# Two tiles, instead of one, get their turned copies of the embeddings from TensorE; gathers run in two groups

## What was changed

Tile 1 also gets its copies by matmuls; `turns` and `x32` are 128 rows high, with zeros in rows 32 to 127, and `x32` lies in the space of `zps`. For both tiles one more matmul turns the fields by 16, so that `za_early` needs no loads. 14 gathers are issued first, then GpSimd waits until ScalarE has made all 8 copies, then 10 more, and after that one gather in each of eight places, where it was two a tile. The column of biases (`cols`) is loaded first on ScalarE's queue. The first set of pairs is handled at tile 1, not 2, and its loads stand one tile earlier on SyncE's queue. In tile 1 ScalarE's and VectorE's orders change, and of tile 0 on TensorE too.

```diff
-SET_AT = (2, 8)
+SET_AT = (1, 8)
-EARLY_GATHERS = 12          # tiles
-EARLY_WRITES = 8
+FIRST_GATHERS = 14          # gathers
+EARLY_GATHERS = 24
+EARLY_WRITES = 9
-        x32 = sb("x32", [FIELDS, N])
-        turns = sb("turns", [FIELDS, 1 + UNIT, P])
+        turns = sb("turns", [P, UNIT + 2, P])
+        xt = sb("xt", [FIELDS, SPREAD, N])
+        za_early = sb("za_early", [FIELDS, SPREAD, N])
+        x32 = zps[:, 0:SPREAD, :].bitcast(F32)
...
# GpSimd
-            for t in range(EARLY_GATHERS):
-                for g in range(GATHERS):
-                    gather(t, g)
-            pool.wait_ge(alone_made, ALONE_EARLY)
+            for n in range(FIRST_GATHERS):
+                gather(n)
+            pool.wait_ge(x_copied, UNIT * SPREAD)
+            for n in range(FIRST_GATHERS, EARLY_GATHERS):
+                gather(n)
             low1(FIRST, 0)
-            gather(EARLY_GATHERS, 0)
+            gather_late(0)
             low1(0, 0)
-            gather(EARLY_GATHERS, 1)
             products_alone_late()
+            gather_late(1)
             low1(2, 0)
             for t in range(1, TILES):
+                low1(0, t)
                 if t in SET_AT:
                     products_set(SET_AT.index(t))
-                low1(0, t)
-                if t + EARLY_GATHERS < TILES:
-                    gather(t + EARLY_GATHERS, 0)
+                gather_late(t + 1)
+                if t < LAST:
+                    low1(1, t)
                 if t in SET_AT:
                     low_set(SET_AT.index(t))
-                if t < LAST:
-                    low1(1, t)
-                if t + EARLY_GATHERS < TILES:
-                    gather(t + EARLY_GATHERS, 1)
                 if t < LAST:
                     low1(2, t)
...
# SyncE
             sp.wait_ge(gathered[0], 16 * GATHERS)
-            load_x32(sp, 0)
+            sp.wait_ge(zeros_made, 2)
+            load_x32(sp, 0, 0)
...
+            for g in range(GATHERS):
+                load_x32(sp, 1, g)
...
-            load_alone(sp, 0)
             load_x(sp, 0, [1])
-            sp.wait_ge(x_written[1], 32)
-            load_other(sp, 1)
-            load_alone(sp, 1)
-            load_x(sp, 1, [0])
...
# ScalarE
-            act.dma_start(turns[:], spreads).then_inc(spreads_in, 16)
+            act.dma_start(cols[:], columns).then_inc(cols_in, 16)
+            act.wait_ge(zeros_made, 1)
+            act.dma_start(turns[0:FIELDS, :, :], spreads).then_inc(spreads_in, 16)
...
             act.dma_start(w1p[:], w1_blocks[:, 0, :, :]).then_inc(w1p_in, 16)
-            act.dma_start(cols[:], columns).then_inc(cols_in, 16)
...
             hidden_out(0, 0)
-            place_other(1)
+            copy_spread(1, 0)
+            copy_spread(1, 1)
             direct_out(0)
+            copy_spread(1, 2)
+            copy_spread(1, 3)
+            copy_turned(1)
+            act.wait_ge(x_copied, UNIT * SPREAD)
             hidden_out(0, 1)
...
             for t in range(1, TILES):
                 round1(0, t)
-                if t in SET_AT:
-                    round_set(SET_AT.index(t))
                 round1(1, t)
                 round_mixed(t)
                 if t + 2 < TILES:
                     place_other(t + 2)
                 round1(2, t)
+                if t in SET_AT:
+                    round_set(SET_AT.index(t))
...
# VectorE
+            nc.vector.memset(turns[:], 0.0).then_inc(zeros_made, 1)
+            nc.vector.memset(x32, 0.0).then_inc(zeros_made, 1)
...
             products_plain(0)
-            products0(1)
+            products_mixed(0)
+            products0_start(1)
             products_alone(1)
             sum_direct(0)
-            products_mixed(0)
             products1(FIRST, 0)
...
# TensorE
+            def spread_x(t):
+                pe.wait_ge(x32_in[t], GATHERS * 16)
+                if t:
+                    pe.wait_ge(z0_made, UNIT * t)
+                    pe.wait_ge(alone_made, t)
+                nc.tensor.matmul(other[:], turns[:, 0, :], x32[:, t, :], start=True, stop=True).then_inc(other_ready, 1)
                 for j in range(UNIT):
+                    if t:
+                        pe.wait_ge(x_copied, (2, 4, 5, 6)[j])
+                    nc.tensor.matmul(spread[t][j], turns[:, 1 + j, :], x32[:, t, :], start=True, stop=True).then_inc(x_spread, 1)
+                pe.wait_ge(x_copied, (1, 7)[t])
+                nc.tensor.matmul(turned[t], turns[:, 1 + UNIT, 0:FIELDS], x32[:, t, :], start=True, stop=True).then_inc(t_spread, 1)
...
             layer0(0)
+            spread_x(1)
             pe.wait_ge(w1p_in, 16)
             layer1_plain(0)
             layer0(1)
+            pe.wait_ge(w1m_low, 1)
+            mixed_highs(0)
             pe.wait_ge(w1_low, 1)
             layer1_high(FIRST, 0)
-            pe.wait_ge(w1m_low, 1)
-            mixed_highs(0)
             mixed_lows(0)
-            layer1_low(FIRST, 0)
             pe.wait_ge(w1_low, 2)
             layer1_high(0, 0)
+            layer1_low(FIRST, 0)
             layer1_high(2, 0)
             layer1_low(0, 0)
```

More of the change, by code:

```diff
@@ L52 @@
 PAIR_TILES = 2
+SPREAD = 2
 ALONE = 2 * PAIR_TILES
-ALONE_EARLY = 2
 SETS = ((2, 3, 4), (5, 6, 7))
-SET_AT = (2, 8)
+SET_AT = (1, 8)
 PAIR_ROWS = HALF * PAIR_TILES
 STACK = 3 * PAIR_ROWS
-EARLY_GATHERS = 12
-EARLY_WRITES = 8
+FIRST_GATHERS = 14
+EARLY_GATHERS = 24
+EARLY_WRITES = 9
 KIND_ALONE = UNIT
@@ L75, in build @@
     assert FIELDS * 2 == HID == DIM and HALF * SPT == P and TILES % PAIR_TILES == 0
-    assert M1 == 2 * LEFTS and M2 == 2 and LOW <= P and TILES > EARLY_GATHERS > EARLY_WRITES
+    assert M1 == 2 * LEFTS and M2 == 2 and LOW <= P and GATHERS * TILES > EARLY_GATHERS > FIRST_GATHERS
     x_dram = nc.dram_tensor("x_rows", (TILES, X_ROWS, N), F32, kind="Internal").ap()
@@ L99, in build @@
         z0 = sb("z0", [P, UNIT, N])
-        za = sb("za", [P, 2, N])
+        za = sb("za", [PAIR_TILES * FIELDS, N])
+        za_early = sb("za_early", [FIELDS, SPREAD, N])
         zq = sb("zq", [P, N])
@@ L146, in build @@
         left = topA[:, 0:LEFTS, :]
-        spread = [y1[:, 0, :], y1[:, 1, :]] + [topA[:, LEFTS + m, :] for m in range(2)]
+        spread = [[y1[:, 0, :], y1[:, 1, :], topA[:, LEFTS, :], topA[:, LEFTS + 1, :]],
+                  [y1[:, 1, :], topA[:, 1, :], y1[:, 1, :], topA[:, 1, :]]]
+        turned = [y1[0:FIELDS, 0, :], y1[0:FIELDS, 1, :]]
         zm = topA[:, LEFTS:LEFTS + MIXED, :]
@@ L167, in build @@
         spreads_in = sem("spreads_in")
-        x32_in = sem("x32_in")
+        x32_in = [sem(f"x32_in{t}") for t in range(SPREAD)]
+        zeros_made = sem("zeros_made")
+        t_spread = sem("t_spread")
+        t_copied = sem("t_copied")
         x_spread = sem("x_spread")
@@ L237, in first_loads @@
         def first_loads(t):
-            return (t // X_SLOTS + (1 if t % X_SLOTS else 0)) * X_LOADS
+            return (t // X_SLOTS + (1 if t % X_SLOTS >= SPREAD else 0)) * X_LOADS
         def second_loads(t):
@@ L253, in load_x, with load_x32 @@
                         src).then_inc((x_second_in if h else x_first_in)[s], 16)
-        def load_x32(eng, g):
+        def load_x32(eng, t, g):
             mine = slice(HALF * g, HALF * (g + 1))
-            eng.dma_start(x32[mine, :].rearrange("f (s d) -> f s d", d=DIM), rows[:, 0, g, :]).then_inc(x32_in, 16)
+            eng.dma_start(x32[mine, t, :].rearrange("f (s d) -> f s d", d=DIM), rows[:, t, g, :]).then_inc(x32_in[t], 16)
         def other_loads(t):
-            return (t // OTHER_SLOTS + t % OTHER_SLOTS) * OTHER_LOADS
+            return t // OTHER_SLOTS * OTHER_LOADS
         def load_alone(eng, t):
-            g = FIELDS * t
+            g = FIELDS * (t - SPREAD)
             for part, row in ((xlow, 0), (xhigh, HALF)):
@@ L291, in _, with gather @@
             pool.wait_ge(rows_known, 1)
-            def gather(t, g):
-                n = GATHERS * t + g
+            def gather(n):
+                t, g = divmod(n, GATHERS)
                 pool.indirect_dma_start(
@@ L307, in products_alone_late @@
             def products_alone_late():
-                for t in range(ALONE):
+                for t in range(SPREAD, ALONE):
                     pool.wait_ge(alone_in[t], 32)
-                nc.gpsimd.tensor_tensor(za[:, 1, :], xlow[:], xhigh[:], ALU.mult).then_inc(alone_late_made, 1)
+                mine = slice(0, PAIR_TILES * FIELDS)
+                nc.gpsimd.tensor_tensor(za[:], xlow[mine, :], xhigh[mine, :], ALU.mult).then_inc(alone_late_made, 1)
             def products_set(k):
@@ L331, in low_set, with gather_late @@
                                         ALU.subtract).then_inc(set_low, 1)
-            for t in range(EARLY_GATHERS):
-                for g in range(GATHERS):
-                    gather(t, g)
-            pool.wait_ge(alone_made, ALONE_EARLY)
+            def gather_late(n):
+                if EARLY_GATHERS + n < GATHERS * TILES:
+                    gather(EARLY_GATHERS + n)
```

(78 more changed lines are left out.)

## The program it belongs to

```python
e = jnp.stack([tbl_f[ids[:, f]] for f in range(32)], axis=1)       # (1024, 32 fields, 64)
hidden = x = e                                                      # two layers, 128 outputs each
for w, b in ((w0, b0), (w1, b1)):
    z = einsum('bhd,bfd->bhfd', hidden, x).reshape(B, -1, 64)       # 32*32, then 64*32 products
    y = relu(einsum('bcd,oc->bod', z, w) + b)
    hidden, direct = y[:, :64], y[:, 64:]                           # the last layer: direct = y
    finals.append(direct)
z = concatenate(finals, axis=1).sum(-1)
h = relu(concatenate([z, dense_ctx], 1) @ W_top1 + b_top1)          # (208, 512)
h = relu(h @ W_top2 + b_top2)                                       # (512, 256)
return h @ W_top3
```

## Where the time went without the edit

| | |
|---|---|
| time, median of 3 runs | 300.84 us (298.25 to 319.69) |
| time of the profiled execution | 297.45 us |
| its span, slowest core (core 3) | 295.5 us (cores 290.2 to 295.5) |
| mean granted clock of the cores | 0.971 to 0.983 |
| PE busy | 265.8 us (90%) |
| GpSimd (POOL) busy | 247.5 us (84%) |
| VectorE (DVE) busy | 228.3 us (77%) |
| ScalarE (ACT) busy | 203.9 us (69%) |
| 24 + 8 gathers, L295 | 32, 958 ns each |
| low parts, L304 | 46, 4596 ns each |

### Its profile

The page is one execution under the profiler, slowest core; times in us unless marked ns, Lnnn a source line. Parts: engine busy times, 40 slices in busy tenths (PEclk is TensorE's granted clock), DMA queues, the critical chain, the costliest instruction groups (busy, mean ns, idle before and its releaser), DMA issues.

```text
span 295.5 us, 3038 instructions; the slowest of 8 cores (290.2 to 295.5 us)
## 1 busy us (share of the span) xinstructions
PE 265.8 (90%) x930; PEld 174.9 (59%) x930; DVE 228.3 (77%) x160; ACT 203.9 (69%) x224; POOL 247.5 (84%) x88
## 2 busy tenths in 40 slices
PE   0496199898986999999999999999999999999995
PEld 0232036556464585858585858585858585858784
DVE  0134395887949696999999969998989898969731
ACT  2041457687298685989889688989797979788503
POOL 4777308999799999999999999999999999999300
PEclk9999569999998999999999999999999999999999
DMA  3699679988697999969883926999988890000000
GB/s 111 101 236 214 144 171 231 213 173 170 123 231 161 230 237 253 225 146 210 187 181 87 233 57 142 212 233 232 215 181 182 175 236 6 0 0 2 0 0 0
DMA packets 22673, 45.37 MB, mean 154 GB/s; under 512 B 13505, under 2 KB 14034, under 8 KB 18690
## 3 DMA queue, kind: packets, MB, share of 16 engines
q1 hardware_dynamic: 20450, 42.05, 64.8%
q10 hardware_dynamic: 1184, 2.09, 2.6%
q0 software_dynamic: 1024, 1.05, 2.1%
HBM read 41.83 MB, written 2.10 MB: 149 GB/s over the span
## 4 chain that ended last, share of the span: by engine, by line
PE 70%; POOL 11%; issue 8%; DMA 3%; another core or an unknown queue 2%; ACT 2%; DVE 2%; POOLq 0%; DVEq 0%; ACTq 0%
PE y L770 24%; PE y L728 14%; PE y L776 13%; POOL zl L304 9%; PE y L750 8%; PE y L757 4%; POOL rows L295 2%; PE y L763 2%; DMA rows<-in_table,table_rows 1%; PE topA L785 1%; PE y L785 1%; PE y L742 1%; DMA id_base<-in_ids 1%; DVE z L650 1%
## 5 line engine op out<-in xcount | busy, mean ns | idle before, releaser
L304 POOL TENSOR_TENSOR zl<-z,zh 128x2048 fp32r<-128x2048 f32 x46 | 210.2, 4596 | 15.6 <-ACT zh L495 12.1
L650 DVE TENSOR_TENSOR z<-topA,xrot 128x2048 f32<-128x2048 f32 x48 | 109.4, 2282 | 6.3 <-POOL zl L304 4.7
L495 ACT ACTIVATE zh<-z 128x2048 fp32r<-128x2048 f32 x48 | 91.8, 1913 | 31.9 <-DVE z L650 31.9
L770 PE MATMUL y<-zh,w1h 128*128 128x512 f32 x192 | 75.0, 391 | 1.2 <-ACT zh L495 1.2
L770 PE MATMUL y<-zh,w1l 128*128 128x512 f32 x192 | 74.8, 390 | 0.0
L478 ACT ACTIVATE topA<-y,cols 32x512 f32<-32x512 f32 (+1 forms) x96 | 62.2, 648 | 9.7 <-remote 7.3
L776 PE MATMUL y<-zl,w1h 128*128 128x512 f32 x192 | 58.9, 430 | 5.1 <-POOL zl L304 5.1
L728 PE MATMUL y<-z,w 128*128 128x512 f32 x128 | 62.3, 633 | 0.0
L776 PEld LDWEIGHTS y<-zl,w1h 128*128 128x128 f32 x192 | 36.0, 190 | 20.5 <-POOL zl L304 7.5
L611 DVE TENSOR_TENSOR z<-other,xrot 128x2048 f32<-128x2048 f32 x15 | 34.3, 2288 | 12.7 <-DMA xrot<-x_rows 6.8
L728 PEld LDWEIGHTS y<-z,w 128*128 128x128 f32 x128 | 26.0, 205 | 30.1 <-issue 28.9
(11 more groups left out here) (60 smaller groups left out, 153.2 us busy)
## 6 DMA issues: line engine op xcount, KB each, us to landing
xrot<-x_rows SPq DMA_DIRECT2D x124, 256.0 KB
xoth<-x_rows SPq DMA_DIRECT2D x60, 64.0 KB, 7.2
x_rows<-rows SPq DMA_DIRECT2D x32, 64.0 KB, 8.3
zps<-zqh SPq DMA_DIRECT2D x12, 64.0 KB, 8.2
z<-in_w ACTq DMA_DIRECT2D x1, 640.0 KB, 4.5
xlow<-x_rows SPq DMA_DIRECT2D x10, 64.0 KB, 3.1
xhigh<-x_rows SPq DMA_DIRECT2D x10, 64.0 KB, 3.5
rows<-in_table,table_rows POOLq DMA_INDIRECT x32, 7.2
```

Of the source, the lines that this page charges most:

```text
L304: nc.gpsimd.tensor_tensor(zl[:, i, :, :], z[:, i, :, :], zh[:, i, :, :].bitcast(F32), ALU.subtract).then_inc(z_low[i], 1)
L495: nc.scalar.activation(zh[:, i, :, :], z[:, i, :, :], ACT.Copy).then_inc(z_high[i], 1)
L650: nc.vector.tensor_tensor(z[:, i, :, :], hidden, x, ALU.mult).then_inc(z_made[i], 1)
L770: mm = nc.tensor.matmul(y1[:, t % 2, :], w[:, i, j, :], zh[:, i, j, :], start=False, stop=False)
```

## Expected

Only time until TensorE is full was taken to count, with GpSimd setting the pace up to tile 3: about 8 us earlier there, less 1 to 2 us for SyncE's queue, leaves 6.5 us; forecast 293 us, range 288 to 300.

## Measured

Run time went up by 3.2%.

The changed kernel took 307.96 us (median of 4, 307.23 to 309.26), the kernel before 299.99 us beside it: a ratio of 1.032 (95% interval 1.021 to 1.043). It is slower. In the profiled execution of the changed kernel it fell on all eight.

What follows compares the result with a forecast made beforehand.

Steps and rivals of the forecast that it cites:

- the work per tile is the same: Behind the start, TensorE full from 100 us: the change pays only what it takes off the time until TensorE is full.
- GpSimd's first subtraction: Start of GpSimd's work, at 44.95 us before: ten gathers after the eighth copy (30 us) end at 42, gaining about 3 us.
- One gather a tile and no wait for the set: GpSimd, tiles 1 to 3: one gather instead of two saves about 3 us, the set of pairs without a wait 2 us.
- The queue order of SyncE: SyncE's queue: the set's loads, ahead of tile 3's turned copies, wait for a product at about 53 us; costs 1 to 2 us.
- What is left of it: Whole kernel: GpSimd about 8 us earlier at tile 3, less 1 to 2 us for the queue, leaves 6.5 us.
- the late column of biases: ScalarE's 7.34 us idle until 33.19 us; loading it first, less about 2 us, readies the first high part some 5 us earlier.
- The rival named for the other side: Tile 3's copies over 10 us late, GpSimd's first subtraction beyond 45 us: 304 us; slower by over 2% had chance 0.06.

## Afterwards

### Why the prediction was wrong

**The direction was wrong, and one step made it so: that behind the start "the work per tile is the same", so that the change pays what it takes off the start.** The work is the same, but the step took for granted, without a reason, that a full TensorE goes on at the clock of before; a loss of clock stood in the sum at nothing. In the changed kernel the granted clock of some or all cores falls to 0.81 at about 37 us and stays there for some 160 us. That is the main cause of the 3.2%: in one execution the cores that fell took 305.0 and 305.4 us and the six that did not 286.7 to 290.6 us, with 285 against 334 matmul records in the same 90 us. At least one pair of cores fell in 13 of 14 executions of the changed kernel, against 9 of 33 of the kernel before, and the slowest core is the time.

**What brings it on.** The spread matmuls now read 128 rows instead of 32, and TensorE reaches full clock at 13 to 17 us instead of about 25 us, by the length of its matmuls. In the kernel before it then stood still again, on the slowest core for 8.7 us up to 35.92 us, and the clock was at 1.2 GHz on all eight cores for a while between 28 and 45 us. In the changed kernel the longest gap there is 1.51 us, and TensorE comes at full clock into the first split products at about 37 us. With the matmuls put back to 32 rows alone, none of 40 pairs fell (297.66 us). With all tall matmuls kept and one wait added, which lets TensorE rest for 5 to 10 us and go on at 1.2 GHz, none of 32 fell, and the kernel took 291.22 and 290.61 us, 2.4% and 2.2% below before (the intervals reach from 1.4% to 3.0%). With tile 1 alone put back to 32 rows, none of 16 fell (293.14 us). With all early gathers issued at once instead, the fall still came in 4 of 4 executions; in the traced one, three cores whose TensorE had stood still for 11 to 13 us did not fall, and two of the five without such a gap did. So the tall matmuls by themselves are not enough, and the gathers beside the split products are not needed. Common to all three kernels without a fall is that the clock was at 1.2 GHz for a while between 25 and 46 us.

Two things stay open. The three kernels without a fall also come later to the split products (39.6 to 48.5 us on the traced cores, against 35.8 to 39.6 us in the changed kernel), and no run separates the low clock from the later arrival. And the low clock does not rule the fall out, since the kernel before has it too and 10 of its 132 pairs were slowed; nor does its absence bring the fall on every core.

The Trainium skill, page "TensorE: Matmul & The Clock Gate", section "Seeing it yourself", tells of a peak-current limiter that puts a whole die to 13/16 of the clock once three of its cores run dense matmuls, and holds it there while the load lasts. The level agrees (0.81). The rest does not: here pairs of cores fall and not dies, the clock comes back after some 160 us under an undiminished load, and the kernel before keeps TensorE full on all cores from 132 to 260 us at the least, mostly without it (10 of 132 pairs). By that rule both kernels would have been low throughout, with no difference between them. Why pairs of cores fall, and what sets it off, is not shown by these runs.

**The other terms, read on cores that did not fall, were nearly right.** In the one execution of the changed kernel in which no core fell it took 291.09 us, where I forecast 293. (The sum does not quite close: 6.5 us off the 300.84 us of the kernel before are 294.3 us.) The numbers are those of the slowest core of either kernel.
- GpSimd's first subtraction: forecast 3 us earlier, because ten gathers come behind the eighth copy, put at 30 us. The eighth copy ended at 29.90 us, and the subtraction started at 42.06 us instead of 44.95.
- One gather a tile and no wait for the set: forecast, with those 3 us, 8 us at tile 3. GpSimd's second subtraction of tile 3 started at 97.06 us instead of 104.47, 7.4 us; the set's product starts at 63.77 us with no wait in front.
- The queue order of SyncE takes back 1 to 2 us: VectorE waited 5.0 us for `xrot` between 56 and 132 us in that execution, against 2.8 us before.
- What is left of it: forecast 6.5 us. ScalarE's last step of layer 1 starts at 282.06 us instead of 288.35, 6.3 us.

**A reading was wrong, and so was a later expectation, and neither stood in the sum.** I read ScalarE's 7.34 us of idleness as the late column of biases, and took 5 us from it for the first high part. With that load alone moved to the front of the kernel before, the wait was still 5.64 us on the same core and the time the same (ratio 0.998); six of the eight cores never had the wait. What it is for was not found. The 3 us of the sum come from the gathers and not from this. And of a rest of TensorE at the start I expected, once the result was known, a cost of 6 to 9 us. Put there on purpose, it moved neither GpSimd's first subtraction (42.18 against 42.06 us) nor the time (290.61 against 291.09 us), so that up to about 42 us TensorE has slack and the path runs through GpSimd. The tall matmuls do pay, but by way of ScalarE's copies, behind which GpSimd's second group of gathers waits: with 32 rows the first subtraction came only at 49.41 us.

**The rival named for the other side** (the queue order and the gathers delay the start) gave 304 us, near the measured time, but by luck: the first subtraction came before 45 us and not behind it, and VectorE waited 5.0 us for its copies and not over 10.

### What to carry to other kernels

When a change makes TensorE busy earlier or more evenly on all cores, look first at the granted clock of each core and at the number of matmuls in a stretch, and only then at busy shares: here the start gained the 6 us that it should, and some 160 us at 0.81 of the clock took them back and 8 us more. Where an engine has slack, its idleness can be worth something: one wait of 5 to 10 us on TensorE turned a kernel 3% slower into one 2% faster. And compare cores within one execution, since those that fell and those that didn't ran the same program from the same start.

### What the runs showed of the hardware

- A third clock level beside 1.2 and 2.4 GHz: 0.81 of full speed. It came between 36 and 38 us on all eight cores of the changed kernel's profiled execution, lasted some 160 us, and went while TensorE was busy without a gap. By the mean clocks (0.87 to 0.90 on the cores that took longer) the same fall seems to lengthen the executions of the kernel before that took 312 to 322 us; none of them was traced.
- It takes the cores in pairs (0 and 1, 2 and 3, ...), in nearly any combination: in the fourteen executions of the changed kernel none, one, two, three and all four pairs were seen.
- Chips seem to differ: 13 of 24 pairs of the changed kernel fell on one, 3 of 16 on another, in six and four executions.
- Matmuls on 32 rows do not hold the clock up as those on 128 rows do: in the kernel with 32 rows TensorE was busy without a gap from 15 to 40 us, and the granted clock still went to 0.50, while in the changed kernel, with the same matmuls on 128 rows, it stayed at 1.00 up to 36 us, although TensorE was busy for only 4.17 us of the 5 from 25 to 30 us.
